# A two-round graph network with a layer-norm stream: six search units moved between the rounds, a split first gate, and a stream that ends in round 2

## The chip, the cores and the metric

The kernel runs on one core of one Trainium2 chip. The metric is the time of one execution in microseconds of device time. Three runs of the kernel before gave 1156.53, 1157.96 and 1158.42 us, a median of 1157.96 us; lower is better.

## The reference, cut to what matters

There are 100,000 nodes of 128 features and 25,000 edges whose destinations are sorted. Two rounds t of a gated message network run over them. The network's weights are small, and only the nodes that are the destination of some edge change.

```python
deg = segment_sum(ones, dst);  has_msg = deg > 0
for t in range(2):
    m = concat([h[src], h[dst]]) @ W_msg[t].T + b_msg[t]
    agg = segment_sum(m, dst)
    gi, gh = agg @ W_ih[t].T + b_ih[t], h @ W_hh[t].T + b_hh[t]
    r = sigmoid(ir + hr);  z = sigmoid(iz + hz);  n = tanh(inn + r * hn)
    h = where(has_msg, (1 - z) * n + z * h, h)
out = layernorm(x + h)
```

For a node without an incoming edge the result is layernorm(2x), which needs no network. The kernel computes that for all 100,000 rows as a stream beside round 1, and then overwrites the rows of the destination nodes.

## The kernel before, in words

**Blocks.** The edges are cut into NB = 49 blocks of 512 slots (four tiles of 128). Step g = 0 to 48 is round 1, block g; step g = 49 to 97 is round 2, block g - 49. In each step TensorE turns the gathered rows of the next block (`turn_src` L513, in round 1 `turn_dst` L522), computes the gates (`gates` L532: nine products of 512 columns in fp32, each recorded as two passes, and three small ones in bf16, into the banks psR, psI, psZ and psN), searches (`find_rows` L579) and turns the new state back (`back` L565). VectorE sums the segments by scans (`scan_src` L898, `scan_dst` L910; in round 2 a product with the degree, `times_deg`, replaces the second), and does `reset_h`, `add_input` L935, `h_minus_n` L942 and `update` L949 and L953. ScalarE does `sigmoid_r` L692, `tanh` L704 and `sigmoid_z` L699. VectorE and ScalarE hand the state to each other several times in a step: `update` of a block needs its `sigmoid_z`, which stands behind `tanh`, which needs `add_input` of the same block.

**The table between the rounds.** Round 2 gathers rows of the state that round 1 left. ScalarE copies each block's turned state into the one buffer `rows` (`evac_rows` L706), SyncE stores it to the table (`rows_store` L332), and GpSimd starts `gather_2` of round 2 only when all 49 stores have landed.

**The search.** A source node's row is its place in the table if it is the destination of some edge, so each source is looked up. The 196 tiles are searched in 66 units of three. A unit is: SyncE loads the sources across all partitions (`src_load` L306, two buffers); ScalarE marks which list heads lie below (`mark_above` L726, two instructions); TensorE takes twelve small products into the bank psV (`find_rows`); ScalarE sums signs (`sum_signs` L738, three instructions, each with the read of its accumulator); VectorE copies the base (`take_base` L1006). After every fourth unit VectorE works out the places (`place` L1016). `search` (L746 for ScalarE, L1037 for VectorE) sums and copies the unit of step g - 1 in step g. Units 0 to 23 lie in the steps 10 to 45 of round 1, about two in three steps; units 24 to 65 lie in the first 42 steps of round 2, one in each.

**The stream.** The 100,000 rows are 98 sub-batches of 128 x 8 rows. A sub-batch is loaded into one of eight ring buffers (`ln_load` L314), measured by VectorE in four instructions (`ln_stats` L983), normalised by ScalarE in eight (`ln_apply` L720) and stored (`ln_store` L320). Once in four sub-batches VectorE works out the coefficients of the four by a chain of 13 small instructions (`ln_root` L990). A load waits until the store of the sub-batch eight before has landed, since it takes that one's buffer. Two sub-batches are measured in each of the steps 0 to 48, the roots stand at the ends of the odd steps, and the two sub-batches after step b's root are applied in the steps that follow. The last four are applied after step 48, between the rounds, and stored there.

**What sets the order.** Every engine runs a list written out by hand. SyncE's list is in order too: a DMA issue that waits holds up every issue behind it. In step b SyncE does `rows_store(b-2)`, `row_load(b+2)`, two `spill` stores, a `src_load`, and then load, store, load, store of the stream. After round 1 the list has `rows_store(47)`, two stream stores, `rows_store(48)` and two more in that order.

**Round 2's end.** `final_row` adds x, `y_stats` and `y_root` give the coefficients, ScalarE applies them (`f_apply` L779) and GpSimd scatters the rows to the output. The scatters start once the whole stream is stored (`OUT_LAG` = 8 blocks late).

Of the kernel before, what the change touches and what calls it, by code (L numbers as in the profile page):

```python
# [13 lines left out]
UNITS_1 = 24  # L14
OUT_LAG = 8
FIRST = 2
# [12 lines left out]
def build(nc, x, src, dst, W_msg, b_msg, W_ih, W_hh, b_ih, b_hh, out):  # L29
# [16 lines left out]
    GUESS = float(0x5f3759df - (1 << 30) - (1 << 22))  # L46
    UNITS = -(-NT // UNIT)
# [3 lines left out]
    UNIT_STEP = [10 + u * 37 // UNITS_1 for u in range(UNITS_1)] + [NB + u for u in range(UNITS - UNITS_1)]  # L51
    UNIT_OF = {g: u for u, g in enumerate(UNIT_STEP)}
    assert len(UNIT_OF) == UNITS and UNIT_STEP[UNITS_1 - 1] < NB - 1 and UNIT_STEP[-1] < 2 * NB - 6

    ctx = ExitStack()
    with ctx:
# [30 lines left out]
        rows = sb("rows", [P, SLOTS])  # L87
# [18 lines left out]
        src_bc = [sb(f"src_bc{k}", [P, UNIT * P]) for k in range(2)]  # L106
# [84 lines left out]
        srcbc_in = sems("srcbc_in", 2)  # L191
# [20 lines left out]
        rows_out = sem("rows_out")  # L212
# [37 lines left out]
        def unit_tiles(u):  # L250
            return range(u * UNIT, min(NT, (u + 1) * UNIT))

# [8 lines left out]
        def _(sp):  # L261
# [44 lines left out]
            def src_load(u):  # L306
                k, t = u % 2, unit_tiles(u)
                n = len(t) * P
                if u >= 2:
                    sp.wait_ge(above_ready, u - 1)  # L310
                sp.dma_start(src_bc[k][:, 0:n], srcf_d[:, t[0] * P:t[0] * P + n].broadcast_to([P, n]))\
                  .then_inc(srcbc_in[k], 16)
# [19 lines left out]
            def rows_store(b):  # L332
                sp.wait_ge(rows_ready, b + 1)
                sp.dma_start(table_rows(0, b), rows[:, :]).then_inc(rows_out, 16)
# [10 lines left out]
            for s in range(2):  # L345
                ln_load(s)
# [4 lines left out]
            src_load(0)  # L351
            src_load(1)

            for b in range(NB + 2):
                if 2 <= b:
                    rows_store(b - 2)
                if b + 2 < NB + 2:
                    row_load(b + 2)
                if b + 1 < NB:
                    spill(b + 1)  # L360
                if b < NB and b in UNIT_OF and UNIT_OF[b] + 2 < UNITS:
                    src_load(UNIT_OF[b] + 2)
                if 2 * b + 2 < SUBS:
                    ln_load(2 * b + 2)
                if b >= 2:
                    ln_store(2 * b - 4)
                if 2 * b + 3 < SUBS:
                    ln_load(2 * b + 3)
                if b >= 2:
                    ln_store(2 * b - 3)  # L370
                if b == NB - 1:
                    sp.wait_ge(deg_out, 8 * 16)
                    deg_load(0)
                    deg_load(1)
# [11 lines left out]
            xd_load(1)  # L386
            for b in range(NB):
# [5 lines left out]
                if u is not None and u + 2 < UNITS:  # L393
                    src_load(u + 2)

        @block.gpsimd
        def _(pool):
# [48 lines left out]
            pool.wait_ge(rows_out, NB * 16)  # L446
# [13 lines left out]
        def _(pe):  # L460
# [103 lines left out]

            def back(g):  # L565
                t, b = divmod(g, NB)
                pe.wait_ge(updated, g + 1)
                if t == 0 and b >= 1:
                    pe.wait_ge(rows_ready, b)
                elif t == 1:  # L570
# [8 lines left out]
            def find_rows(u):  # L579
                pe.wait_ge(above_ready, u + 1)  # L580
                if u >= 1:
                    pe.wait_ge(signs_done, u)
                    pe.wait_ge(base_done, u)
                else:
                    pe.wait_ge(tables_ready, 1)
                for i in range(len(unit_tiles(u))):
                    n = 0
                    for c in range(2):
                        for tab in (hi_tab, lo_tab):
                            last = nc.tensor.matmul(psV[:, i * (P + 1):(i + 1) * (P + 1)],  # L590
# [48 lines left out]
            for g in range(2 * NB):  # L639
# [5 lines left out]
                if g == NB:  # L645
                    pe.wait_ge(w_ready, 2)
                gates(g)
# [6 lines left out]
                if g == LAST:  # L654
                    back(g)
                    turn_src(NB)
# [3 lines left out]
        def _(act):  # L660
# [45 lines left out]
            def evac_rows(b):  # L706
                act.wait_ge(back_done, b + 1)
                if b >= 1:
                    act.wait_ge(rows_out, b * 16)
                nc.scalar.activation(rows[:, :], psH[:, :], ACT.Copy).then_inc(rows_ready, 1)  # L710

            def ln_apply(s, r0, r1):
                if not 0 <= s < SUBS:
                    return
                q, n, v = s // QUAD, sub_p(s), s // QUAD % 2
                if r0 == 0:
                    act.wait_ge(ln_coef, q + 1 if q < QUADS else q + 1 + s % QUAD)
                for r in range(r0, r1):
# [4 lines left out]
                if r1 == SUB:  # L723
                    last.then_inc(ln_done, 1)

            def mark_above(u):  # L726
                n = len(unit_tiles(u)) * P
                act.wait_ge(srcbc_in[u % 2], (u // 2 + 1) * 16)
# [4 lines left out]
                for c in range(2):  # L733
                    last = nc.scalar.activation(above[c][0:rank(c), 0:n], src_bc[u % 2][0:rank(c), 0:n], ACT.Sign,  # L734
# [3 lines left out]
            def sum_signs(u):  # L738
                act.wait_ge(found, u + 1)
                for i, t in enumerate(unit_tiles(u)):  # L740
                    V = psV[:, i * (P + 1):i * (P + 1) + P]
# [18 lines left out]
            for b in range(NB):  # L760
# [3 lines left out]
                ln_apply(2 * b - 4, 0, 4)  # L764
                sigmoid_r(b)
                search(b)
                ln_apply(2 * b - 4, 4, 8)
                ln_apply(2 * b - 3, 0, 2)
                tanh(b)
                ln_apply(2 * b - 3, 2, 6)  # L770
# [3 lines left out]
                ln_apply(2 * b - 3, 6, 8)  # L774
            evac_rows(LAST)
            for s in range(2 * NB - 4, SUBS):
                ln_apply(s, 0, SUB)
# [22 lines left out]
        def _(dve):  # L800
# [177 lines left out]
            def ln_stats(s, pairs):  # L978
                k, n, v = s % LN_RING, sub_p(s), s // QUAD % 2
                if pairs[0] == 0:  # L980
                    dve.wait_ge(ln_in[k], (s // LN_RING + 1) * 16)
                for j in pairs:
                    last = nc.vector.bn_stats(st[v][0:n, s % QUAD * (SUB // 2) + j, :],  # L983
                                              lnbuf[k][0:n, 2 * j:2 * j + 2, :].rearrange("p r f -> p f r"))
                if pairs[-1] == SUB // 2 - 1:
                    last.then_inc(ln_bn, 1)
# [19 lines left out]
            def take_base(u):  # L1006
# [4 lines left out]
                                      psV[:, 0:n * (P + 1)].rearrange("p (a b) -> p a b", b=P + 1)[:, :, P:P + 1])\  # L1011
# [24 lines left out]

            def search(g):  # L1037
                if g - 1 in UNIT_OF:
                    u = UNIT_OF[g - 1]
                    take_base(u)  # L1040
                    if u % BATCH == BATCH - 1 or u == UNITS - 1:
                        place(u // BATCH)
# [54 lines left out]
            for b in range(NB):  # L1097
# [7 lines left out]
                ln_stats(2 * b, range(0, 2))  # L1105
                reset_h(b)
                ln_stats(2 * b, range(2, 4))
                ln_stats(2 * b + 1, range(0, 1))
                add_input(b)
                ln_stats(2 * b + 1, range(1, 3))  # L1110
                h_minus_n(b)
                ln_stats(2 * b + 1, range(3, 4))
                if b % 2 == 1:
                    ln_root(b // 2, 2 * b - 2, 2 * b + 2)
            update(LAST)
            for s in range(QUADS * QUAD, SUBS):
                ln_root(QUADS, s, s + 1)
# [28 lines left out]

            scan_src(NB)
            times_deg(0)
            for b in range(NB):
# [8 lines left out]
                if b >= 2:  # L1158
                    final_row(b - 2)
                    y_stats(b - 2)  # L1160
                reset_h(g)
                if b >= 3 and b % 2 == 1:
                    y_root(m, range(0, 6))
                add_input(g)
                if b >= 3 and b % 2 == 1:
                    y_root(m, range(6, 12))
                h_minus_n(g)
            update(2 * NB - 1)
# [26 lines left out]
```

## Time and profile before

| | us |
|---|---|
| median of three runs | 1157.96 |
| profiled execution | 1157.93 |
| its span | 1156.1 |
| PE busy | 1038.9 |
| DVE busy | 893.1 |
| ACT busy | 764.3 |
| POOL busy | 787.2 |

The span is the time from the first instruction to the last in the profiled execution; the execution's own time is a little longer. Busy time is summed over the span, so it averages stages with different limits: some 50 us of set-up, round 1, the stretch between the rounds, round 2, and the last scatters. PE is TensorE's matmuls, DVE VectorE, ACT ScalarE, POOL GpSimd and SP SyncE.

### The profile page before, as it was taken

Reading aid. Unit: us, or ns where it says so; the run is one execution under the profiler, and the core shown is the slowest. Engines: PE = TensorE matmul, PEld = TensorE weight load, DVE = VectorE, ACT = ScalarE, POOL = GpSimd, SP = SyncE. Lnnn points to the kernel's source line nnn. Section 1 sums busy time; section 2 is a strip of 40 time slices with the busy share of each in tenths; the row PEclk is TensorE's granted clock in tenths of the full one; section 3 lists DMA queues with packets and bytes.
Section 4 is the critical chain, followed back from the end, with each engine's and each line's share of the span. In section 5 each row is a group of like instructions: output and inputs, shape, how many; then the busy total and the mean of one; then the engine's idle time right before and its main releaser. Section 6 shows DMA issues by size and latency. Waiting matters only on the chain.

```text
span 1156.1 us, 15486 instructions
## 1 busy us (share of the span) xinstructions
PE 1038.9 (90%) x3894; PEld 507.4 (44%) x3894; DVE 893.1 (77%) x2176; ACT 764.3 (66%) x1904; POOL 787.2 (68%) x791
## 2 busy tenths in 40 slices
PE   1699899999999999999953999999999999999990
PEld 1344444445444445444421445444445444454430
DVE  2689998888898898888871687777777778777872
ACT  0168679999898999999874455555555555554341
POOL 5767667776766777667005647777777777777775
PEclk9899999989999999999985999999999999999995
DMA  4579899999999999999955444444444444443310
GB/s 110 140 276 328 271 291 344 343 310 336 322 326 327 344 317 348 338 321 329 315 195 164 113 119 134 131 135 131 125 137 128 136 137 127 125 131 110 114 58 33
DMA packets 121671, 246.29 MB, mean 213 GB/s; under 512 B 27887, under 2 KB 52691, under 8 KB 121582
## 3 DMA queue, kind: packets, MB, share of 16 engines
q1 hardware_dynamic: 92206, 193.72, 48.9%
q0 software_dynamic: 25088, 49.87, 15.8%
q10 hardware_dynamic: 4288, 1.71, 0.6%
q8 instruction: 32, 0.52, 0.2%
q14 instruction: 57, 0.47, 0.1%
HBM read 143.84 MB, written 102.93 MB: 213 GB/s over the span
## 4 chain that ended last, share of the span: by engine, by line
PE 44%; DVE 21%; ACT 18%; issue 7%; DMA 6%; SPq 2%; POOL 1%; DVEq 0%; ACTq 0%; POOLq 0%
ACT lnbuf L720 10%; DVE st L983 5%; PE psN L558 4%; PE psR L543 4%; PE psR L545 4%; PE psZ L563 4%; PE psI L560 4%; PE psZ L562 4%; PE psZ L561 4%; PE psI L559 4%; PE psR L547 4%; DMA h_rows<-rows 3%; PE psV L590 2%; DVE aT L906 2%; DVE dhT L915 2%
## 5 line engine op out<-in xcount | busy, mean ns | idle before, releaser
L720 ACT ACTIVATE lnbuf<-lnbuf,small 128x128 f32<-128x128 f32 (+1 forms) x784 | 321.2, 487 | 5.1 <-DVE small L972 4.2
L407 POOL DMA_INDIRECT srcbuf<-h_rows,pos x196 | 195.7, 998 | 126.2 <-issue 121.9
L407 POOL DMA_INDIRECT srcbuf<-in_x,idx x188 | 191.0, 1016 | 95.2 <-issue 54.3
L439 POOL DMA_INDIRECT out_rows<-h,idx x196 | 202.1, 1031 | 73.5 <-issue 58.6
L407 POOL DMA_INDIRECT dstbuf<-in_x,idx x188 | 181.6, 966 | 57.3 <-issue 56.7
L704 ACT ACTIVATE rn<-rn,bias 128x512 f32<-128x512 f32 x98 | 70.8, 722 | 151.4 <-DVE rn L935 151.3
L983 DVE BATCH_NORM_STATS2 st<-lnbuf 128x6 f32<-128x256 f32 x392 | 148.1, 419 | 3.7 <-DMA lnbuf<-in_x 3.7
L692 ACT ACTIVATE rn<-psR,bias 128x512 f32<-128x512 f32 x98 | 66.6, 680 | 106.4 <-PE psR L549 106.4
L906 DVE TENSOR_TENSOR_SCAN aT<-same,aT,psS 128x512 f32<-128x512 bf16 x96 | 122.2, 1273 | 3.2 <-PE psS L519 3.2
L949 DVE TENSOR_TENSOR dd<-zz,dd 128x512 f32<-128x512 f32 x98 | 67.8, 692 | 70.6 <-ACT zz L699 70.5
L559 PE MATMUL psI<-aT,WA 128*128 128x512 f32 x196 | 103.6, 611 | 0.0
L560 PE MATMUL psI<-dhT,WD 128*128 128x512 f32 x196 | 102.0, 602 | 0.0
L545 PE MATMUL psR<-aT,WA 128*128 128x512 f32 x196 | 101.2, 598 | 0.0
L699 ACT ACTIVATE zz<-psZ,bias 128x512 f32<-128x512 f32 x98 | 66.6, 680 | 51.9 <-PE psZ L563 51.9
L547 PE MATMUL psR<-dhT,WD 128*128 128x512 f32 x196 | 100.1, 592 | 0.0
L562 PE MATMUL psZ<-aT,WA 128*128 128x512 f32 x196 | 100.1, 592 | 0.0
L563 PE MATMUL psZ<-dhT,WD 128*128 128x512 f32 x196 | 100.1, 592 | 0.0
L929 DVE SCALAR_TENSOR_TENSOR rn<-psN,bias,rn 128x512 f32<-128x512 f32 x98 | 72.6, 740 | 28.0 <-PE psN L558 27.6
L519 PE MATMUL psS<-idw,srcbuf 128*128 128x128 f32 x392 | 60.4, 277 | 36.5 <-DMA srcbuf<-h_rows,pos 27.0
L784 ACT ACTIVATE h<-h,f_small 128x128 f32<-128x128 f32 x196 | 79.9, 482 | 5.3 <-DVE f_small L972 5.3
L935 DVE TENSOR_TENSOR rn<-rn,psI 128x512 f32<-128x512 f32 x98 | 66.4, 677 | 16.1 <-PE psI L560 15.8
L734 ACT ACTIVATE above<-src_bc,edge_col 128x384 f16<-128x384 f32 (+1 forms) x132 | 73.2, 609 | 0.0
(191 smaller groups left out, 1864.0 us busy)
## 6 DMA issues: line engine op xcount, KB each, us to landing
lnbuf<-in_x SPq DMA_DIRECT2D x97, 512.0 KB, 7.2
out_rows<-lnbuf SPq DMA_DIRECT2D x97, 512.0 KB, 6.6
same<-rows_d SPq DMA_DIRECT2D x98, 128.0 KB
h_rows<-srcbuf SPq DMA_DIRECT2D x49, 256.0 KB, 4.6
xd_spill<-dstbuf SPq DMA_DIRECT2D x49, 256.0 KB, 5.1
h_rows<-rows SPq DMA_DIRECT2D x49, 256.0 KB
deg_rep<-deg_d SPq DMA_DIRECT2D x49, 256.0 KB, 3.3
dstbuf<-xd_spill SPq DMA_DIRECT2D x49, 256.0 KB, 2.8
```

The costliest lines, as they stand in the source:

```text
L407: nc.gpsimd.indirect_dma_start(out=buf[:, tcol(t)], out_offset=None, in_=rows_of, in_offset=bass.IndirectOffsetOnAxis(ap=index(t), axis=0) ...
L439: nc.gpsimd.indirect_dma_start(out=out, out_offset=bass.IndirectOffsetOnAxis(ap=idx[:, 2, c:c + 1], axis=0), in_=h1[:, tcol(c)], in_offset ...
L545: nc.tensor.matmul(psR[:, :], WA[t][:, r_], aT[v][:, :], start=False, stop=False)
L547: nc.tensor.matmul(psR[:, :], WD[t][:, r_], dhT[v][:, :], start=False, stop=False)
L559: nc.tensor.matmul(psI[:, :], WA[t][:, n_], aT[v][:, :], start=False, stop=False)
L560: nc.tensor.matmul(psI[:, :], WD[t][:, n_], dhT[v][:, :], start=False, stop=True).then_inc(i_done, 1)
L562: nc.tensor.matmul(psZ[:, :], WA[t][:, z_], aT[v][:, :], start=False, stop=False)
L563: nc.tensor.matmul(psZ[:, :], WD[t][:, z_], dhT[v][:, :], start=False, stop=True).then_inc(z_done, 1)
L720: last = nc.scalar.activation(lnbuf[s % LN_RING][0:n, r, :], lnbuf[s % LN_RING][0:n, r, :], ACT.Identity, bias=small[v][0:n, 4, c:c + 1], ...
L784: last = nc.scalar.activation(h1[:, c], h1[:, c], ACT.Identity, bias=S[:, 4, o:o + 1], scale=S[:, 3, o:o + 1])
L906: nc.vector.tensor_tensor_scan(aT[v][:, :], same[v][:, :], psS[:, :], aT[1 - v][:, SLOTS - 1:SLOTS] if b >= 1 else 0.0, ALU.mult, ALU.add) ...
L983: last = nc.vector.bn_stats(st[v][0:n, s % QUAD * (SUB // 2) + j, :], lnbuf[k][0:n, 2 * j:2 * j + 2, :].rearrange("p r f -> p f r"))
```

## The change

1. **Search units.** Round 1 keeps 17 units instead of 24, in every second or third step from 10 to 44. Units 17 to 22 (`BETWEEN`) are done between the rounds, and units 23 to 65 in the first 43 steps of round 2. The units between the rounds use the banks psD and psV in turn, so that a unit's products need only wait for the sums of the unit before the last. `src_bc` has three buffers.
2. **The first gate of round 2.** `first_gates(0)` issues nine of the twelve products of step 49 (those that read the state, the degree product and the degree rows) after the last `back` of round 1 and before units 18 to 22; `first_gates(1)` issues the other three, on the gathered sums, in step 49.
3. **The stream.** Sub-batch s is measured in step s*52//98 instead of s//2, so that the stream ends in step 52, in round 2. Two sub-batches are applied per step, in none of the steps 10, 27 and 44, and four in step 52; 88 are applied by the end of step 48, where the kernel before has 94. In SyncE's list `stream(g)` alternates loads for step g + 1 with the stores of step g.
4. **The rows.** `rows` has two buffers, with a semaphore for each, and the last two `rows_store` follow directly on round 1's list on SyncE.

```diff
-UNITS_1 = 24
+UNITS_1 = 17
+UNITS_2 = 6
+MORE = 3
+    STAT_STEP = [s * (NB + MORE) // SUBS for s in range(SUBS)]
+    APPLY_STEP = [STAT_STEP[min(SUBS - 1, s // QUAD * QUAD + QUAD - 1)] + 1 + s % QUAD // 2 for s in range(SUBS)]
...
-        rows = sb("rows", [P, SLOTS])
+        rows = [sb(f"rows{k}", [P, SLOTS]) for k in range(2)]
...
+        def unit_bank(u):
+            return psD if u >= UNITS_1 and (u - UNITS_1) % 2 == 0 else psV
...
+            def stream(g):
+                loads = [s for s in range(SUBS) if STAT_STEP[s] == g + 1]
+                stores = [s for s in range(SUBS) if APPLY_STEP[s] == g]
+                for n in range(max(len(loads), len(stores))):
+                    for s in loads[n:n + 1]:
+                        ln_load(s)
+                    for s in stores[n:n + 1]:
+                        ln_store(s)
...
+                if b in UNIT_OF:
+                    src_load(UNIT_OF[b] + 3)
+                stream(b)
+            rows_store(NB - 2)
+            rows_store(NB - 1)
+            sp.wait_ge(deg_out, 8 * 16)
+            deg_load(0)
+            deg_load(1)
...
             xd_load(0)
             xd_load(1)
+            for u in BETWEEN:
+                src_load(u + 3)
...
+            def first_gates(part):
+                if part == 0:
+                    pe.wait_ge(w_ready, 2)
+                    pe.wait_ge(r_ready, g)
+                    pe.wait_ge(updated, 1)
+                    nc.tensor.matmul(psR[:, :], WH[t][:, 0:P], h, start=True, stop=False)
+                    pe.wait_ge(scanned, g + 1)
+                    nc.tensor.matmul(psR[:, :], WD[t][:, r_], dhT[v][:, :], start=False, stop=False)
...
+                else:
+                    pe.wait_ge(scan_a, g + 1)
+                    nc.tensor.matmul(psR[:, :], WA[t][:, r_], aT[v][:, :], start=False, stop=True).then_inc(r_done, 1)
+                    nc.tensor.matmul(psI[:, :], WA[t][:, n_], aT[v][:, :], start=False, stop=True).then_inc(i_done, 1)
+                    nc.tensor.matmul(psZ[:, :], WA[t][:, z_], aT[v][:, :], start=False, stop=True).then_inc(z_done, 1)
...
                 if g == LAST:
+                    find_rows(BETWEEN[0])
                     back(g)
+                    first_gates(0)
+                    for u in BETWEEN[1:]:
+                        find_rows(u)
                     turn_src(NB)
...
+            mark_above(BETWEEN[0])
             evac_rows(LAST)
-            for s in range(2 * NB - 4, SUBS):
-                ln_apply(s, 0, SUB)
+            for u in BETWEEN[1:]:
+                mark_above(u)
+                sum_signs(u - 1)
+            sum_signs(BETWEEN[-1])
...
                 search(g)
+                ln_apply(g, 0, 4)
                 sigmoid_r(g)
                 if b >= 4:
                     f_apply(b - 4)
+                ln_apply(g, 4, 10)
                 tanh(g)
+                ln_apply(g, 10, None)
                 sigmoid_z(g)
...
+            dve.wait_ge(z_done, NB - 1)
+            times_deg(0)
+            for u in BETWEEN:
+                settle(u)
             scan_src(NB)
-            times_deg(0)
```

## Rows read from the trace of the kernel before

**Rows 1.** Stretches: window, length, PE, PEld, DVE, ACT, POOL, clock, DMA share, GB/s
```profile
163.68:586.34 422.66, 407.23 (x1536) 199.76 (x1535) 371.63 (x884) 391.50 (x991) 276.09 (x280) 0.98 0.95 327
...
596.41:638.26 41.85, 13.37 (x36) 6.51 (x37) 11.12 (x35) 16.55 (x40) 17.60 (x19) 0.59 0.46 147
...
679.20:1070.97 391.77, 391.77 (x1558) 191.56 (x1555) 302.87 (x739) 218.08 (x565) 301.21 (x298) 1.00 0.45 130
```
**Rows 2.** Timeline of ScalarE, start and length: `sigmoid_z`, steps 9, 17-19, 48
```profile
163.97 0.67 ACT L699 ACTIVATE zz<-psZ,bias 128x512 f32<-128x512 f32 x1
...
253.32 0.70 ACT L699 ACTIVATE zz<-psZ,bias 128x512 f32<-128x512 f32 x1
264.66 0.67 ACT L699 ACTIVATE zz<-psZ,bias 128x512 f32<-128x512 f32 x1
274.54 0.67 ACT L699 ACTIVATE zz<-psZ,bias 128x512 f32<-128x512 f32 x1
...
595.74 0.67 ACT L699 ACTIVATE zz<-psZ,bias 128x512 f32<-128x512 f32 x1
```
**Rows 3.** Timeline of VectorE: a root's first instruction, and `update` behind its last
```profile
230.77 0.18 DVE L958 TENSOR_SCALAR small<-st 128x32 f32<-128x32 f32 x1
...
233.55 0.68 DVE L949 TENSOR_TENSOR dd<-zz,dd 128x512 f32<-128x512 f32 x1
```
**Rows 4.** Waits of VectorE: total us, times, longest
```profile
DVE base L1010 <- ACT psV L742: 13.2, 12, 1.1
```
**Rows 5.** Chain of waits near 180 us: one unit's sums and marks on ScalarE
```profile
179.74 1.04 ACT psV L742 x6
180.78 1.01 ACT above L734 x2
```
**Rows 6.** Timeline: a store on SyncE, VectorE's measuring in the next step
```profile
383.63 0.34 SPq L323 DMA_DIRECT2D out_rows<-lnbuf  x1
...
394.73 1.09 DVE L983 BATCH_NORM_STATS2 st<-lnbuf 128x6 f32<-128x256 f32 x3
```
**Rows 7.** Stream loads, 163 to 586 us: who waited for them; issue to landing
```profile
  DVE st L983: 0.2, 1
...
DMA to landing us min/median/max: 6.0/7.3/10.2
```
**Rows 8.** Stream stores, 163 to 586 us: issue to landing
```profile
DMA to landing us min/median/max: 2.9/6.6/9.5
```
**Rows 9.** The page: GB/s by fortieths; an issue's count, KB, us to landing
```profile
GB/s 110 140 276 328 271 291 344 343 310 336 322 326 327 344 317 348 338 321 329 315 195 164 113 119 134 131 135 131 125 137 128 136 137 127 125 131 110 114 58 33
...
dstbuf<-xd_spill SPq DMA_DIRECT2D x49, 256.0 KB, 2.8
```
**Rows 10.** Timeline of ScalarE between the rounds: the last applies
```profile
604.59 12.39 ACT L720 ACTIVATE lnbuf<-lnbuf,small 128x128 f32<-128x128 f32 x32
```
**Rows 11.** Timeline there: SyncE's last rows stored, GpSimd's first gather
```profile
611.24 0.43 SPq L334 DMA_DIRECT2D h_rows<-rows  x1
...
615.17 0.95 POOL L407 DMA_INDIRECT srcbuf<-h_rows,pos  x1 [63.07 <-issue]
```
**Rows 12.** Timeline of TensorE: step 49's first products, its unit, step 50
```profile
628.03 1.92 PE L543 MATMUL psR<-h,WH 128*128 128x512 f32 x2
629.74 1.57 PE L545 MATMUL psR<-aT,WA 128*128 128x512 f32 x2
...
638.10 0.22 PE L590 MATMUL psV<-hi_tab,above 128*128 128x129 f16 x1
...
638.79 0.61 PE L519 MATMUL psS<-idw,srcbuf 128*128 128x128 f32 x4
...
642.36 0.37 PE L555 MATMUL psZ<-degl,WB 6*128 6x512 bf16 x1
...
647.92 0.22 PE L590 MATMUL psV<-hi_tab,above 128*128 128x129 f16 x1
```
**Rows 13.** Timeline of ScalarE, step 49: `tanh`
```profile
636.45 0.72 ACT L704 ACTIVATE rn<-rn,bias 128x512 f32<-128x512 f32 x1 [3.24 <-DVE rn L935]
```

More of the change, by code:

```diff
@@ L105, in build @@
         above = [sb(f"above{c}", [P, UNIT * P], F16) for c in range(2)]
-        src_bc = [sb(f"src_bc{k}", [P, UNIT * P]) for k in range(2)]
+        src_bc = [sb(f"src_bc{k}", [P, UNIT * P]) for k in range(3)]
         hi_tab = [sb(f"hi_tab{c}", [P, P + 1], F16) for c in range(2)]
@@ L344, in _ @@
             spill(0)
-            for s in range(2):
-                ln_load(s)
+            for s in range(SUBS):
+                if STAT_STEP[s] == 0:
+                    ln_load(s)
             for f, d, done in ((f_deg, deg_d, deg_out), (f_idx[2], srcf_d, srcf_out)):
@@ L350, in _ @@
             sp.wait_ge(srcf_out, 2 * 16)
-            src_load(0)
-            src_load(1)
-            for b in range(NB + 2):
+            for u in range(3):
+                src_load(u)
+            for b in range(NB):
                 if 2 <= b:
                     rows_store(b - 2)
-                if b + 2 < NB + 2:
-                    row_load(b + 2)
+                row_load(b + 2)
                 if b + 1 < NB:
                     spill(b + 1)
[L361 to L374, printed above, removed]
+                if b in UNIT_OF:
[6 more added lines that the diff above has]
+            deg_load(1)
             def xd_load(b):
@@ L392, in _ @@
                 u = UNIT_OF.get(NB + b)
-                if u is not None and u + 2 < UNITS:
-                    src_load(u + 2)
+                if u is not None and u + 3 < UNITS:
+                    src_load(u + 3)
+                stream(NB + b)
         @block.gpsimd
@@ L445, in _ @@
                 pool.wait_ge(src_spilled[k], (LAST - k) // RING * 16 + 16)
-            pool.wait_ge(rows_out, NB * 16)
+            for k in range(2):
+                pool.wait_ge(rows_out[k], (LAST - k) // 2 * 16 + 16)
             for b in range(NB):
@@ L567, in back @@
                 pe.wait_ge(updated, g + 1)
[L568 to L570 removed]
+                if t == 0:
+                    if b >= 1:
+                        pe.wait_ge(rows_ready, b)
+                else:
                     pe.wait_ge(rows_ready, NB)
@@ L645, in _ @@
                 if g == NB:
-                    pe.wait_ge(w_ready, 2)
-                gates(g)
+                    first_gates(1)
+                else:
+                    gates(g)
                 if g < 9:
@@ L707, in evac_rows, with ln_apply @@
                 act.wait_ge(back_done, b + 1)
[L708 to L718, printed above, removed]
+                if b >= 2:
+                    act.wait_ge(rows_out[b % 2], b // 2 * 16)
+                nc.scalar.activation(rows[b % 2][:, :], psH[:, :], ACT.Copy).then_inc(rows_ready, 1)
+            def ln_apply(g, i0, i1):
+                for s, r in APPLIES[g][i0:i1]:
+                    q, n, v = s // QUAD, sub_p(s), s // QUAD % 2
+                    if r == 0:
+                        act.wait_ge(ln_coef, q + 1 if q < QUADS else q + 1 + s % QUAD)
                     c = s % QUAD * SUB + r
@@ L733, in mark_above @@
                 for c in range(2):
-                    last = nc.scalar.activation(above[c][0:rank(c), 0:n], src_bc[u % 2][0:rank(c), 0:n], ACT.Sign,
+                    last = nc.scalar.activation(above[c][0:rank(c), 0:n], src_bc[u % 3][0:rank(c), 0:n], ACT.Sign,
                                                 bias=edge_col[0:rank(c), c:c + 1])
```

116 lines of the change are left out of this document (72 added, 44 removed).

## The prediction

> **What bounds the kernel now.** I read the busy time by stretch first. In round 1 no engine and no queue is idle for long: in 422.66 us PE is busy 407.23, ACT 391.50, DVE 371.63, and the DMA share is 0.95 at 327 GB/s. In round 2 PE is busy every microsecond of 391.77 us. In the 41.85 us between the rounds PE does 13.37 us of work at a granted clock of 0.59 [rows 1]. So round 2 pays for each PE instruction, the stretch between pays for a chain of waits, and round 1 needs a closer look.
>
> The timeline of `sigmoid_z` shows its rhythm. From step 9 to step 48 there are 39 intervals in 595.74 - 163.97 = 431.8 us, 11.1 each. Step 18, which follows a root, took 264.66 - 253.32 = 11.3; step 19, which doesn't, took 9.9 [rows 2]. The reason is on DVE: the root's chain runs from 230.77 to `update` at 233.55, 2.8 us [rows 3], and `update`, the scans, `add_input`, `tanh`, four applies and `sigmoid_z` are one ring through DVE and ACT that comes round once a step. ACT's share behind `tanh` hides part of the root; 11.3 - 9.9 = 1.4 us stay. A step without a root before it loses 1.1 us more where it copies a unit's base, since DVE then waits for ACT's sums (12 waits, 13.2 us) [rows 4]. With that, 20 x 11.3 + 12 x 11.0 + 7 x 9.9 = 427.3; the 4.5 us left over I give to the six `place` chains. The ring accounts for round 1; the DMA rate isn't what ends the waits, as DVE waited for stream loads once, 0.2 us [rows 7].
>
> **Round 1, the ring: 11 us less.** Counted from the new step lists for the same 39 steps: 18 follow a root (11.3), 6 others copy a base (11.0), 15 do neither (9.9), and four `place` chains remain (0.75 each): 203.4 + 66.0 + 148.5 + 3.0 = 420.9, so 431.8 - 420.9 = 11 us. The three steps without applies give nothing of their own, as each has a root at its end, which holds `update` anyway. PE's seven units fewer (0.69 us each, 638.10 to 638.79 [rows 12]) lie beside this ring. Bounds: 5 us, if ACT and PE, now nearly as long per step as the ring, each delay it here and there; 14, if all of the base waits went.
>
> **Round 1, the stream's loads: 10 us more.** A load waits for the store of the sub-batch eight before. The old list puts at least a step between them. With 98 sub-batches in 52 steps, the second load of a step follows the first store of the same `stream(g)`, and waits for that very store, for sub-batches 24 to 32, 56 to 64 and 88 to 96 (the even ones). SP stands still meanwhile; behind it wait the second store, `rows_store`, `row_load` and the spills. Up to step 48 that is 13 loads in three stretches.
>
> The first of a stretch comes just in time. The store at 383.63 would let its load go when landed, and the load is wanted by the third instruction of the group at 394.73, so 395.4, 11.8 us later in a step of 10.9 [rows 6]; in the new steps of 9.9 to 11.3 us it is about 10.6. Needed are 6.6 for the store [rows 8], 0.3 to issue, and 3.5 for a load with nothing ahead of it (2.8 for a lone transfer of half the size [rows 9] and 0.7 for the other half at 327 GB/s): 10.4.
>
> The following ones come late by what SP's cycle exceeds the ring's. A step moves 3.6 MB (two loads, two stores, rows, spills, gathers); at 348 GB/s, the best fortieth of the span, that is 10.4 us. Each cycle now has an emptied queue once, for 0.3 us of issue and the start and end of a lone transfer, 2.0 us (2.8 less 0.75 for its bytes) [rows 9]. If gathers fill that hole entirely, nothing is late against the ring's mean of 10.6: 0 us. If nothing fills it, the cycle is 12.7 and ten loads are 2.1 late each: 21 us. The gathers' half megabyte fills part of it, and I take a cycle of 11.6, 1.0 late ten times: 10 us.
>
> The Trainium skill, "DMA: Bandwidth & Descriptors", in the section on the anatomy of one DMA, speaks against this part: each DMA has a fixed cost of about 2.0 us, mostly the wait for the write to be confirmed, and the issuing sequencer does the waiting. By it store and load in series can't overlap their ends, which is the 12.7 us cycle, and the total would be 1173. The rows' 2.0 us agree with the page's size; whether the hole is filled no row here shows.
>
> **Between the rounds: 4 us less.** Today `evac_rows` of the last block waits until 604.1 for the one buffer, just ahead of 32 applies of 12.39 us from 604.59 on [rows 10]; the last `rows_store` stands behind two stream stores and goes at 611.24, and the gather starts at 615.17 [rows 11]. With two buffers and the store ahead of the queue: `sigmoid_z` ends at 596.4, the other copy and two applies take it to 597.6, the mark of unit 17 (1.0 [rows 5]) to 598.6, its products and the turn on a slow PE to 601.4, the copy to 602, the store lands by 606.5. The gather gains 9 us. But it is no longer last. Nine products need `times_deg`, whose `deg_load` stands behind the rows' store on SP: about 607.5. Five of the nine are big ones, 1.71 us each at the low clock (628.03 to 629.74) and half that at the high [rows 12], so they end near 615. Units 18 to 22 follow, each at least 1.04 + 1.01 us of ACT [rows 5] and, on the slow clock, 2.7: 625 to 627.5. Then sums, base, `scan_src` (1.25), a turn and three products of 0.86 to 1.71 each: Z is complete at 630.6 to 636. Today it is at 638.10 [rows 12]. That is 2 to 7.5 us; I take 4, as PE starts cold and its units are short.
>
> A clock row first: with PE mostly waiting the grant was 0.59 [rows 1], and step 49's first big products took 1.71 us, the 1.2 GHz level [rows 12]. The Trainium skill's "TensorE: Matmul & The Clock Gate", in "Why this matters for your kernels", advises against idle gaps so that the clock stays up. If the units keep it at 2.4 GHz, the turn and the three products save 0.6 + 2.6 us and Z comes at 632 at the latest: 1160.
>
> **Round 2, the stream's end: 8 us more.** Steps 49 to 51 have 16 applies each: 6.2 us at 0.387 [rows 10], with 2.05 for the unit [rows 5] and about 1.8 for the gates 10.1, which just fits PE's step (9.8 us from 638.10 to 647.92 [rows 12], and four turns of 0.11 with a `back`). Step 52 has 32, and 22 of them stand between `tanh` and `sigmoid_z`: 8.5 us. In step 49's times `tanh` ends at 637.1 [rows 13]; `sigmoid_z` would end at 646.3, and PE wants it for the next step's first `psZ` product at 642.36 [rows 12]. PE waits 3.9 us at least. Moreover step 51 now holds the two single roots on DVE ahead of `update`, at most 2.8 each [rows 3], and makes `tanh` of step 52 late by some 4. With both, 8; bounds 3.9 and 9.5. Nothing gives this back, PE being the bound. GpSimd's scatters, nearly without a pause in round 2, wait first for `f_apply` of that stretch and shift with it.
>
> **Small terms.** One more unit in round 2: 0.7 us. The third `src_bc` buffer and the `src_load`s behind `xd_load` wait on marks far ahead of their use: 0, at most one load of 3 us between the rounds if a mark waits. Round 2's places come one step later; the gathers run three blocks ahead: 0.
>
> **Sum.** The profiled execution took 1157.93 us, a span of 1156.1 and 1.8 around it, and equals the median of 1157.96. 1157.9 - 11 + 10 - 4 + 8 + 0.7 = 1161.6: about 1162, slower by 0.3%.
>
> **The rivals.**
> - *The late loads are hidden* (other side). The gathers fill the hole in the queue, and the 10 us vanish: 1151.6. It decides at a cycle of 10.6 us. For it: only 0.2 us of waits on loads today [rows 7], stores that land in 2.9 at best [rows 8]. Against it: the 0.95 DMA share [rows 1].
> - *The loads are wholly serial.* 21 in place of 10: 1173. For it the 2.0 us of a lone transfer; against it that a slower step also frees the queue.
> - *The end of the stream is half hidden*, DVE having the time for the roots: 3.9 in place of 8, 1157.5, no change. For it DVE's 302.87 of 391.77 us in round 2 [rows 1]; against it the order `update`, scan, `reset_h`.
> - *The clock stays up*: 1160, above.
>
> **How the numbers follow.** The forecast gets 0.36 (its own range 1158 to 1167), hidden loads 0.32, serial loads 0.13, half hidden end 0.14, the clock 0.05. About 0.2%, 2.3 us, is what a measurement of this kernel can tell from no change. Faster: 0.31 from hidden loads and 0.04 from the half hidden end, 0.35. Same: 0.03 of the forecast, 0.01, 0.07 and 0.02 of the others, 0.13. Slower: the rest, 0.52. The range from 1147 (hidden loads and 5 us from the other bounds) to 1171 leaves out most of the serial case.
>
> **What would show it.** Right: `sigmoid_z` of round 1 alternating near 9.9 and 11.3, but DVE waiting for `lnbuf` loads in steps 12 to 16, 29 to 33 and 46 to 48 by 10 us together; the rows stored near 10 us earlier after the last `sigmoid_z`; PE waiting for `sigmoid_z` of step 52 by 8 us; 43 steps with a unit in round 2. Wrong: no such load waits, or round 1 unchanged without them; the Z products of step 49 as late as today.

## The result and the profile after

The changed kernel takes 1182.62 us (median of four runs, 1181.06 to 1183.51) against 1158.19 for the kernel before beside it: a ratio of 1.0209, 95% interval 1.0193 to 1.0226. The forecast was 1162 with a range of 1147 to 1171; the sign was the likelier one of the forecast, the size was missed. The profiled execution took 1182.09 us, its span is 1180.3. PE is busy 1057.7 us (18.8 more), DVE 892.5, ACT 764.4 and POOL 786.3, these three as before.

The ends of `sigmoid_z`, read as in [rows 2], put the 24 us where they arose:

| stretch | before, us | after, us | difference | forecast |
|---|---|---|---|---|
| round 1, step 9 to 48 | 431.77 | 441.99 | +10.2 | -1 (-11 and +10) |
| step 48 to 49 | 42.59 | 45.38 | +2.8 | -4 |
| step 49 to 53 | 40.54 | 51.56 | +11.0 | +8 |
| step 53 to 97 | 445.63 | 446.33 | +0.7 | +0.7 |

First the stretches of the changed kernel (columns as in [rows 1]): round 1, the stretch between, the stream's end, round 2 behind it; and out of round 1 steps 28 to 34, a stretch with late loads, and steps 35 to 41, one without.

```profile
163.94:605.94 442.00, 413.07 (x1471) 199.77 (x1469) 367.65 (x852) 367.92 (x908) 275.10 (x279) 0.97 0.90 302
605.94:651.31 45.37, 29.30 (x129) 15.66 (x129) 13.04 (x38) 23.77 (x74) 23.60 (x25) 0.65 0.56 176
651.31:693.43 42.12, 32.93 (x123) 15.64 (x123) 31.27 (x101) 36.47 (x99) 11.95 (x12) 0.91 0.66 202
702.87:1094.00 391.13, 391.13 (x1562) 191.71 (x1561) 302.35 (x738) 219.82 (x573) 301.10 (x296) 1.00 0.46 130
...
365.20:454.76 89.56, 80.76 (x287) 38.99 (x285) 68.12 (x165) 69.67 (x177) 55.04 (x58) 0.94 0.86 284
454.76:530.71 75.95, 72.98 (x267) 35.56 (x267) 66.98 (x152) 69.34 (x172) 54.98 (x57) 1.00 0.97 327
```

Seven late steps take 89.56 us, the seven after them 75.95. The late ones move fewer bytes a second, 284 GB/s at a share of 0.86 against 327 at 0.97: the queues are not fuller there, they stand empty more often. The waits over the whole span (us in total, times, longest) name what DVE and PE stand for; in [rows 7] the first of them was 0.2 us, and 25.5 of its 26.5 us fall in steps 13 to 48 here:

```profile
DVE st L1040 <- DMA lnbuf<-in_x: 26.5, 11, 4.0
DVE dhT L980 <- DMA deg_rep<-deg_d: 8.9, 1, 8.9
PE psZ L574 <- ACT zz L753: 33.5, 24, 7.2
```

Where the late loads come from is seen in SyncE's timeline of steps 30 to 32 (start, length of the issue), which answers [rows 6]:

```profile
393.61 0.43 SPq L335 DMA_DIRECT2D out_rows<-lnbuf  x1
...
399.11 0.33 SPq L330 DMA_DIRECT2D lnbuf<-in_x  x1
399.48 0.72 SPq L335 DMA_DIRECT2D out_rows<-lnbuf  x1
406.13 0.33 SPq L330 DMA_DIRECT2D lnbuf<-in_x  x1
406.51 0.43 SPq L335 DMA_DIRECT2D out_rows<-lnbuf  x1
...
412.00 0.55 SPq L330 DMA_DIRECT2D lnbuf<-in_x  x1
412.59 0.49 SPq L335 DMA_DIRECT2D out_rows<-lnbuf  x1
420.02 0.33 SPq L330 DMA_DIRECT2D lnbuf<-in_x  x1
420.39 0.45 SPq L335 DMA_DIRECT2D out_rows<-lnbuf  x1
```

Each load goes 5.5 to 7.4 us after the stream store issued just ahead of it, when that has landed. It is not one load of a step that waits in this way, as the forecast had it, but both: the second (406.13, 420.02) for the first store of its step, the first (399.11, 412.00) for the second store of the step before, which went late for the same reason. SP's cycle, from second load to second load, is 13.9 us there.

Between the rounds, the timeline of SyncE, VectorE, GpSimd, TensorE and ScalarE (answering [rows 10 to 13]):

```profile
609.65 1.91 SPq L346 DMA_DIRECT2D h_rows<-rows  x2
611.61 2.53 SPq L316 DMA_DIRECT2D deg_rep<-deg_d  x2
...
617.78 0.69 DVE L980 TENSOR_TENSOR dhT<-deg_rep,h 128x512 f32<-128x512 f32 x1 [8.92 <-DMA deg_rep<-deg_d]
...
618.10 1.19 POOL L425 DMA_INDIRECT srcbuf<-h_rows,pos  x1 [55.39 <-DMA h_rows<-rows]
...
618.53 2.07 PE L594 MATMUL psR<-dhT,WD 128*128 128x512 f32 x2 [6.23 <-DVE dhT L980]
...
627.20 1.34 PE L605 MATMUL psZ<-dhT,WD 128*128 128x512 f32 x2
638.80 1.06 PE L538 MATMUL psS<-idw,srcbuf 128*128 128x128 f32 x4
641.71 1.09 PE L538 MATMUL psS<-idw,srcbuf 128*128 128x128 f32 x4 [1.85 <-DVE aT L963]
...
645.45 1.02 PE L610 MATMUL psZ<-aT,WA 128*128 128x512 f32 x2
...
629.32 1.12 ACT L786 ACTIVATE above<-src_bc,edge_col 128x384 f16<-128x384 f32 x2 [16.06 <-PE psV L639]
...
648.33 2.41 ACT L772 ACTIVATE lnbuf<-lnbuf,small 128x128 f32<-128x128 f32 x6
650.64 0.67 ACT L753 ACTIVATE zz<-psZ,bias 128x512 f32<-128x512 f32 x1
```

The last rows are stored at 611.25 (the second of the two issues), 5.3 us after the last `sigmoid_z` (605.94); in [rows 11] it was 14.8 us. But the deg load stands behind them on SP and lands near 617.7; DVE waits 8.9 us for it and TensorE 6.2 for DVE; ScalarE's third mark waits 16.1 for unit 18's products, which stand behind the nine on TensorE. The gathered rows, on their way from 618.10, aren't turned before 638.80. Z is complete at 646.5, and `sigmoid_z` starts 4.2 us later, since the applies of step 49 stand ahead of it, six of them behind `tanh`.

The stream's end is step 52, the timeline of ScalarE, VectorE and TensorE (the second line answers [rows 3]):

```profile
673.50 0.67 ACT L753 ACTIVATE zz<-psZ,bias 128x512 f32<-128x512 f32 x1
676.65 0.68 DVE L1006 TENSOR_TENSOR dd<-zz,dd 128x512 f32<-128x512 f32 x1
683.68 0.72 ACT L758 ACTIVATE rn<-rn,bias 128x512 f32<-128x512 f32 x1 [2.54 <-DVE rn L992]
684.31 8.55 ACT L772 ACTIVATE lnbuf<-lnbuf,small 128x128 f32<-128x128 f32 x22
692.77 0.67 ACT L753 ACTIVATE zz<-psZ,bias 128x512 f32<-128x512 f32 x1
...
693.49 0.60 PE L574 MATMUL psZ<-degl,WB 6*128 6x512 bf16 x1 [7.16 <-ACT zz L753]
694.02 2.08 PE L577 MATMUL psN<-h,WH 128*128 128x512 f32 x2
```

`update` of step 51 starts 2.5 us after its `sigmoid_z` ended (674.17), behind the two roots; that of step 52 starts at once. After TensorE's wait of 7.16 us the next pair of passes takes 2.08 us; in [rows 12] such a pair takes 1.92 at 1.2 GHz.

### The profile page after: what moved, and what is told of

It is laid out like the page before. It is cut to its first block, busy times and chain, and to the rows that moved or that the text cites. A ratio compares the mean times of both kernels' runs of the same rounds, so it can differ in the third digit from the quotient of the medians.

```text
span 1180.3 us, 15485 instructions
## 1 busy us (share of the span) xinstructions
PE 1057.7 (90%) x3894; PEld 515.2 (44%) x3894; DVE 892.5 (76%) x2176; ACT 764.4 (65%) x1904; POOL 786.3 (67%) x791
## 4 chain that ended last, share of the span: by engine, by line
PE 42%; DVE 23%; DMA 13%; ACT 10%; issue 7%; SPq 3%; POOL 1%; DVEq 0%; ACTq 0%; POOLq 0%
DMA out_rows<-lnbuf 9%; ACT lnbuf L772 5%; DVE st L1040 5%; PE psN L577 4%; PE psI L579 3%; PE psI L578 3%; PE psZ L580 3%; PE psZ L582 3%; PE psZ L581 3%; PE psR L562 3%; PE psR L564 3%; PE psR L566 3%; DVE aT L963 3%; DVE dhT L972 2%; DVE rn L992 2%
## 5 line engine op out<-in xcount | busy, mean ns | idle before, releaser
L425 POOL DMA_INDIRECT srcbuf<-in_x,idx x188 | 187.9, 999 | 108.1 <-issue 55.0
L1040 DVE BATCH_NORM_STATS2 st<-lnbuf 128x6 f32<-128x256 f32 x392 | 148.6, 418 | 26.8 <-DMA lnbuf<-in_x 26.5
L578 PE MATMUL psI<-aT,WA 128*128 128x512 f32 x194 | 106.2, 631 | 0.0
L579 PE MATMUL psI<-dhT,WD 128*128 128x512 f32 x194 | 104.7, 623 | 0.0
L786 ACT ACTIVATE above<-src_bc,edge_col 128x384 f16<-128x384 f32 (+1 forms) x132 | 73.1, 608 | 16.7 <-PE psV L639 16.1
```

What stands on the lines that cost most here:

```text
L425: nc.gpsimd.indirect_dma_start(out=buf[:, tcol(t)], out_offset=None, in_=rows_of, in_offset=bass.IndirectOffsetOnAxis(ap=index(t), axis=0) ...
L578: nc.tensor.matmul(psI[:, :], WA[t][:, n_], aT[v][:, :], start=False, stop=False)
L579: nc.tensor.matmul(psI[:, :], WD[t][:, n_], dhT[v][:, :], start=False, stop=True).then_inc(i_done, 1)
```

## The experiments

Three sets of four, each beside the kernel before. The first set undoes one suspected cost at a time.

**Nine stream buffers.**

```diff
-LN_RING = 8
+LN_RING = 9
-        rows = [sb(f"rows{k}", [P, SLOTS]) for k in range(2)]
+        rows = [sb("rows", [P, SLOTS]), deg_rep[1]]
...
             deg_load(0)
+            sp.wait_ge(rows_out[1], NB // 2 * 16)
             deg_load(1)
```

> Changed kernel with nine stream buffers in place of eight (the second rows buffer lies over the idle second deg_rep buffer, whose load then waits for the last odd rows store). No load then needs a store of its own step. Theory A (the loads that stand behind a store just issued cost round 1 the 26.5 us that DVE waited for lnbuf loads): the waits go, sigmoid_z of step 9 to step 48 takes 414 to 420 us instead of 442.0, the whole about 1157 (1154 to 1162). Rival B (the bytes of two loads and two stores a step are too many for the queues, whatever waits for what): the waits move to other steps or other loads, the 39 steps stay above 430 us, the whole above 1172.

Measured: 1154.5 us, ratio 0.9974 (0.9965 to 0.9984); step 9 to 48 in 417.25 us. Of these waits two are left, both ahead of step 9 (at 51 and 65 us):

```profile
DVE st L1041 <- DMA lnbuf<-in_x: 3.6, 2, 1.8
```

Theory A. The same bytes in the same steps, without a load that waits for a store just issued, take 24.7 us less in round 1 and 28 in all. That one buffer turns the changed kernel from slower into slightly faster.

**Stores ahead of loads.**

```diff
-                for n in range(max(len(loads), len(stores))):
-                    for s in loads[n:n + 1]:
-                        ln_load(s)
-                    for s in stores[n:n + 1]:
-                        ln_store(s)
+                for s in stores:
+                    ln_store(s)
+                for s in loads:
+                    ln_load(s)
```

> Changed kernel, eight buffers, but SP issues a step's stores ahead of its loads: store, store, load, load instead of load, store, load, store. In the late stretches a step then stands still for one store's landing and not for two. Theory A (the price is SP's serial waits, two of 5 to 6 us in each late step): half of the 26.5 us or more comes back, the whole 1163 to 1170. Rival B (the queues' bytes set the price): within 3 us of the changed kernel, 1180 to 1185. Rival C (the loads come later, as they now stand behind the applies of their step): slower than the changed kernel, above 1186.

Measured: 1265.36 us, ratio 1.0923 (1.0904 to 1.0942). Rival C, and far beyond it:

```profile
DVE st L1039 <- DMA lnbuf<-in_x: 109.8, 61, 5.1
```

A store on SP waits for the applies of its step, and now both loads of every step wait behind it: 61 waits instead of 11, and step 9 to 48 in 509.55 us. Here what SP's list holds ahead of a load weighs more than what the load itself waits for.

**The last three sub-batches one step apart.**

```diff
+    APPLY_STEP[-3:] = [APPLY_STEP[-4] + k for k in (1, 2, 3)]
     STEPS = APPLY_STEP[-1] + 1
```

> Changed kernel with the last three sub-batches applied one step apart (steps 53, 54, 55) instead of all in step 52, which keeps 8 applies of its 32. Theory A (the 22 applies between tanh and sigmoid_z of step 52 are the stall): PE's wait of 7.2 us and the half-speed products behind it go, steps 49 to 53 shrink by 8 to 11 us, the whole 1172 to 1175. Rival B (the two single roots at the end of step 51 hold update and make tanh of step 52 late by themselves): 3 to 4 us only, the whole near 1179, with PE still waiting 3 us or more for sigmoid_z of step 52.

Measured: 1194.73 us, ratio 1.0303 (1.0276 to 1.0330), 12 us slower than the changed kernel; neither theory. The steps 49 to 53 shrink as A says, from 51.56 to 42.28 us (step 52 from 19.26 to 10.79: the two roots still hold `update` for 2.5 us there, but with no applies between `tanh` and `sigmoid_z` only some 0.5 us of it shows). But step 53 to 97 grows from 446.33 to 464.90. GpSimd's timeline, and TensorE's waits, show why:

```profile
716.09 1.12 POOL L458 DMA_INDIRECT out_rows<-h,idx  x1 [38.97 <-DMA out_rows<-lnbuf]
...
PE psS L539 <- DMA srcbuf<-h_rows,pos: 10.6, 12, 3.4
```

The first scatter waits for the stream's last store and goes at 716.09 instead of 698.52. GpSimd, which needs 10.5 us for a block (four gathers and four scatters of 1.0 and 0.3 us between them), can't make that up against steps of 10.24 us, and TensorE waits twelve times for gathered rows, 10.6 us together; the changed kernel has no such wait.

**The deg loads in step 45.**

```diff
-            sp.wait_ge(deg_out, 8 * 16)
-            deg_load(0)
-            deg_load(1)
...
+                if b == NB - 4:
+                    sp.wait_ge(deg_out, 8 * 16)
+                    deg_load(0)
+                    deg_load(1)
```

> Changed kernel with the two deg loads of round 2's first blocks issued in step 45, ahead of the last rows stores and not behind them. Theory A (times_deg, which waited 8.9 us for the load, starts the nine products and all units behind them): the nine products begin about 7 us earlier and Z of step 49 is complete 5 to 8 us earlier; 1175 to 1178. Rival B (the stretch ends with the units' chain of marks, products and sums on a slow clock, or with the gather of the first rows): under 2 us, 1180 to 1184.

Measured: 1173.24 us, ratio 1.0125 (1.0108 to 1.0142). `times_deg` waits for nothing:

```profile
611.31 0.68 DVE L981 TENSOR_TENSOR dhT<-deg_rep,h 128x512 f32<-128x512 f32 x1
...
620.00 1.02 PE L606 MATMUL psZ<-dhT,WD 128*128 128x512 f32 x2
```

Theory A, and more than it said: step 48 to 49 falls by 10.1 us to 35.32. The last of the nine products takes 1.02 us in place of 1.34, and before it three pairs that took 1.9 to 2.1 now take 1.0 to 1.1: TensorE no longer waits 6.2 us ahead of them, and its granted clock over the stretch is 0.74 in place of 0.65.

The second set undoes parts of the change, and puts mends together.

**The stream's old schedule, the rest of the change kept.**

```diff
-MORE = 3
+MORE = 0
...
                 sum_signs(u - 1)
+                if u == BETWEEN[1]:
+                    ln_apply(NB, 0, None)
...
```

> Changed kernel with the stream's old schedule (two sub-batches a step, none in round 2; the 32 applies that are left over stand between the rounds, behind the sums of unit 17), so only the units, the second rows buffer and the split first gates stay changed. Theory A (the stream's end costs steps 49 to 53 some 15 us in all, the late loads 26 and more in round 1, and seven units fewer are worth only some 5 us of its ring): round 1 (sigmoid_z of step 9 to 48) about 426, between the rounds 41 to 45, then 10.2 a step at once; the whole 1150 to 1157. Rival B (the longer schedule of the stream gave the ring its gain, not the units): round 1 stays at 430 to 432, the whole 1157 to 1161.

Measured: 1150.63 us, ratio 0.9939 (0.9924 to 0.9954); round 1 in 426.36 us, step 48 to 49 in 40.60, then 10.2 a step. Theory A. The units, the second rows buffer and the split gates together are a gain of 7.5 us; the stream's longer schedule took it and 24 more.

**The first gates whole.**

```diff
-                    first_gates(0)
                     for u in BETWEEN[1:]:
...
                 if g == NB:
-                    first_gates(1)
-                else:
-                    gates(g)
+                    pe.wait_ge(w_ready, 2)
+                gates(g)
```

> Changed kernel with the first gates of round 2 whole again behind the gather; the units 18 to 22 then stand right behind the last back on PE. Theory A (the split is what makes the stretch long: nine cold products that wait for the deg load stand ahead of the units, so these begin at 629 and not at 611): the stretch from sigmoid_z of step 48 to that of step 49 falls from 45.4 to 38 to 41, the whole 1174 to 1179. Rival B (the split saves what it was written for, the products behind the gather; and the units wait for the deg load on DVE anyway, where the base copies stand behind times_deg): 45 to 50 us, the whole 1182 to 1188.

Measured: 1177.38 us, ratio 1.0171 (1.0155 to 1.0187); step 48 to 49 in 39.81. Theory A: as long as the nine products wait for the deg load, the split costs 5.6 us. With the deg loads early the split stretch came to 35.32; the whole gates with an early deg load were not tried.

**The old schedule with the deg loads early.** The two edits above in one kernel.

> The kernel with the stream's old schedule, and the deg loads in step 45. Theory A (as with the longer schedule, the deg load is what the units stand behind): another 5 to 9 us less than without it, 1143 to 1150. Rival B (the 32 applies, 12.4 us on ACT among the units' marks and sums, now set the end of the stretch): 0 to 4 us less.

Measured: 1149.91 us, ratio 0.9930 (0.9917 to 0.9944), 0.7 less than without. Rival B: the chain of waits that ends the stretch (39.55 us) now runs through the 32 applies among the marks, 12.4 us from 599.09 on.

**Three mends together.** Nine buffers, the first deg load early, and

```diff
+    APPLY_STEP[-2:] = [APPLY_STEP[-3] + 1] * 2
     STEPS = APPLY_STEP[-1] + 1
```

> Changed kernel with three mends together: nine stream buffers, the deg load of round 2's first block in step 45, and the stream's tail of step 52 halved (the last two sub-batches in step 53; not three steps, so that the last store lands before the first scatter). Theory A (the terms are separate and add: 28 for the loads, 9 for the deg load, some 6 for half of the tail): 1137 to 1142, below the kernel before by 16 or more. Rival B (GpSimd, which needs 10.5 us for a block of gathers and scatters in round 2 against PE's 10.24, becomes the end's bound as soon as PE gains): 1143 to 1150, with PE waiting for src rows somewhere in round 2.

Measured: 1147.93 us, ratio 0.9907 (0.9892 to 0.9922). Rival B. Round 1 is 416.56, step 48 to 49 is 35.43, step 49 to 55 is 6.2 us less than in the changed kernel; of these 41.5 us only 34.7 arrive. The timelines of GpSimd and TensorE:

```profile
667.90 1.02 POOL L460 DMA_INDIRECT out_rows<-h,idx  x1 [26.85 <-issue]
...
1053.02 0.66 PE L541 MATMUL psS<-idw,srcbuf 128*128 128x128 f32 x4 [0.49 <-DMA srcbuf<-h_rows,pos]
1063.36 0.66 PE L541 MATMUL psS<-idw,srcbuf 128*128 128x128 f32 x4 [0.57 <-DMA srcbuf<-h_rows,pos]
```

The first scatter went 30.6 us earlier than in the changed kernel, `sigmoid_z` of step 53 38.4 us earlier (664.50 against 702.87): in each of the steps 92 to 96 TensorE waits 0.5 to 0.8 us for rows, and step 91 to 97 takes 61.32 in place of 57.08.

The third set asks whether GpSimd really holds the end, and goes on from there.

**Without the fourth scatter of each block.**

```diff
-                for t in range(TILES):
+                for t in range(TILES - 1):
                     c = b * TILES + t
```

> The kernel with the three mends, without the fourth scatter of each block: a quarter of the first EP output rows keep the stream's values. Theory A (GpSimd holds PE back in the last steps of round 2): sigmoid_z of step 60 to step 97, 379.75 us, goes back to 374.6 as in the changed kernel, the whole falls by 5 to 8 us to 1140 to 1143. Rival B (PE alone sets round 2): those steps as they are, the whole 1146 to 1148.

This kernel leaves a quarter of the destination rows with the stream's values; it only serves to time GpSimd. Measured: 1137.30 us, ratio 0.9825 (0.9808 to 0.9841). Step 60 to 97 is back at 374.62. Theory A; the fall of 10.6 is more than the 5 to 8 expected, as the scatters behind the last step are fewer too (32.6 us from the last `sigmoid_z` to the end before, 28.3 now).

**The stream one and two steps shorter, with the three mends.**

```diff
-MORE = 3
+MORE = 2
```

> The kernel with the three mends, and the stream one step shorter (98 sub-batches in 51 steps, last applies in step 52). Theory A (round 2's end comes some 479 us after the first scatter, as GpSimd is as long as PE there; in the kernel with the three mends the last stream store, landed at 667.5, held the first scatter until 667.9): the first scatter now waits for f_apply only, goes near 661, and the whole is 1140 to 1144. Rival B (the last store is not what sets the end, PE is): 1146 to 1149, whenever the first scatter goes.

Measured: 1144.77 us, ratio 0.9888 (0.9872 to 0.9905), between the two theories, 0.8 us above the range of A. The first scatter now waits for `f_apply` and goes at 664.35, 3.6 us earlier, as A says, and the last steps are back at their old length. But round 1 takes 424.73, 8.2 us more than with the longer schedule, so the gain is smaller than it could be.

The second of the two:

```diff
-MORE = 3
+MORE = 1
```

> As before it, the stream two steps shorter (50 steps, last applies in step 51). Theory A (once the stores are out of the way, f_apply of the first pair holds the first scatter, and a further step changes nothing there; round 2 has one step less with 16 applies, 1.2 us, round 1 a few applies more): within 2 us of the kernel with 51 steps. Rival B (the longer list of the stream is what gave the ring its 9 us): 2 to 5 us slower than that.

Measured: 1140.74 us, ratio 0.9854 (0.9837 to 0.9870), neither theory: 4 us faster than with 51 steps, not within 2 and not slower. Round 1 is the same (424.47); step 49 to 53 is 39.20 in place of 41.98, and the first scatter follows that:

```profile
659.12 1.02 POOL L460 DMA_INDIRECT out_rows<-h,idx  x1 [10.88 <-ACT h L841]
```

**Four units between the rounds.**

```diff
-UNITS_1 = 17
-UNITS_2 = 6
+UNITS_1 = 19
+UNITS_2 = 4
```

> The kernel with 51 stream steps, and four units between the rounds, 19 in round 1 (17 and 6 before). Theory A (with the deg load early the stretch ends with ACT's marks and sums, 1.12 + 1.13 us a unit): the stretch between the rounds, 35.4 us, loses 3 to 4.5; round 1 takes up to 2.2 more for two base copies; the whole 1 to 4 us less. Rival B (the gather of the first rows is what the stretch ends with, then): 0 to 2 us more.

Measured: 1140.07 us, ratio 0.9848 (0.9831 to 0.9864), the lowest median with all the scatters, 4.7 less than with six units (and 0.7 below the kernel with 50 steps, too little to rank the two). Theory A, and more than it said: step 48 to 49 falls from 35.16 to 29.32, round 1 grows by 1.1. Now TensorE does wait for gathered rows there, 2.4 and 3.6 us:

```profile
609.70 1.12 PE L541 MATMUL psS<-idw,srcbuf 128*128 128x128 f32 x4 [2.37 <-DMA srcbuf<-h_rows,pos]
```

So the changed kernel with nine buffers, an early deg load, a halved tail, a stream of 51 steps and four units between the rounds beats both kernels: 1.5% below the one before. Four units were not tried with the stream of 50 steps.

## Why the prediction was wrong, step by step

The sum of the forecast was 1161.6, the result 1182.6. Of these 21.0 us the late loads are 14.7, the stretch between the rounds 6.8 and the stream's end 3.0; the ring gave 3.5 more than forecast.

**The loads behind stores: the step that failed.** The mechanism and the place were right (sub-batches 24 to 32, 56 to 64 and 88 to 96; DVE waits in those steps alone, 25.5 us in ten waits up to step 48). The size was not: +10, with 21 as the upper bound, became 24.7, shown by the ninth buffer. DVE waited ten times, as counted (with some luck: twice in step 16, not at all in step 47), but 2.55 us on average; I had taken 1.0 and bounded it by 2.1. That bound came from a cycle of 12.7 us, the bytes' time of 10.4 with one emptied queue a step. The seven late steps took 89.56 / 7 = 12.8 us each, and SP's cycle in the worst of them 13.9, at 284 GB/s: not bytes plus a hole, but two landings in a row. I had let the first load of a late step find its store landed; it doesn't, once the step before was late. The rival of wholly serial loads, 1173, was the nearest in kind, and it too counted one wait a step. The Trainium skill's "DMA: Bandwidth & Descriptors", in the section on the anatomy of one DMA, describes a DMA issued by GpSimd; it has the issuing sequencer do the waiting and puts the fixed cost near 2.0 us. The stores here are SyncE's. The trace agrees on who waits; a stream store of 512 KB took 5.5 to 7.4 us to land in these rows, with spills and gathers beside it, and it is this measured landing that the chain pays.

**The ring: mechanism right, 14.5 instead of 11, its bound being 14.** With the waits gone round 1 took 417.25. The plain count of the forecast, 18 x 11.3 + 6 x 11.0 + 15 x 9.9 = 417.9, hits it; the 3.0 us added for `place` chains don't show in it. Three other lists agree: by the same prices 426.2 for the old schedule with 17 units (measured 426.36), 425.9 for 51 steps (424.73) and 424.8 for 50 (424.47); the list with 19 units, 428.1, is 2.3 off (425.81). What made up the 4.5 us in the kernel before that I put down to `place` stays open. By this count the gain is not in the longer schedule as such but in units that fall where a root holds `update` anyway (6 other base copies, against 11 to 14 in the other lists). With the three mends, going from 52 to 51 stream steps adds 8.0 us by the count, and 8.2 were measured.

**Between the rounds: the deg load was priced right, what hangs on it was not.** It landed 11.8 us after the last `sigmoid_z` (forecast 11.1), and the rows went 9.5 us earlier, as said; the gather gained 6.6 and not 9, and nothing waited for it. But the nine products ended 22.6 us after it and not 18.6, nearly all at half speed. What follows them took 17.9 us, within the forecast's 15.6 to 21, so that Z was complete 1.2 us sooner than before and not 4. Then the 16 applies of step 49, which I had set against a steady step, stood in front of `sigmoid_z`: 4.2 us more. -4 became +2.8. And 10 us of the stretch hung on the deg load's place in SP's list, as its move to step 45 showed; I had costed that load without asking what it would be worth elsewhere.

**The stream's end: 11 instead of 8.** TensorE waited 7.16 us for `sigmoid_z` of step 52 (forecast 8). What the forecast missed is in steps 50 and 51, which took 1.4 us each more than 16 applies "just fitting" allowed. Both of its reasons show in step 52: the roots of step 51 held `update` for 2.5 us, and the 22 applies stood behind the `tanh` that this made late. The roots' share can't be read off the spread applies, where the hold was as long and cost 0.5 us because nothing stood behind `tanh`. With the three mends steps 52 and 53 have 16 applies each: step 52, behind the roots, took 13.09 us, step 53 took 11.50 (VectorE's other work differs a little too). How much of the 7.16 us is the roots' no run shows by itself.

**"PE being the bound" of round 2 is half the truth.** From the first scatter to the end of the span pass 479.9 us in the kernel before, 481.8 after, 481.0 with nine buffers, 478.6 with the three mends, 476.6 with the spread tail and 480.6 with 50 steps. GpSimd is as long as PE there, so a gain of PE's in round 2 counts only if the first scatter, held by `f_apply` or by the stream's last store, comes earlier by as much. The one more unit cost 0.7 us, as forecast.

## What to carry to other kernels

When a ring of buffers is rescheduled, list for each load the store that it waits for and what stands between them in the issuing queue: a load right behind its own store pays a full landing, and in an in-order queue that lateness makes the next load do so too. Price such a chain by the landings seen in series, not by bytes. Before spending a gain on one bound engine, find the second engine of the same length, and what starts it.

## What was not expected of the hardware

Two serial landings a step, 5.5 to 7.4 us each, lowered the core's DMA rate from 327 to 284 GB/s: a core can wait for its queues while they carry less. GpSimd's indirect transfers of 128 rows cost about 1.0 us of the engine each and 0.3 between, so eight a block make 10.5 us, a bound in round 2 that its busy share of 67% over the span doesn't show. TensorE's pairs of passes took about 1.9 to 2.1 us right after waits of 6 and 7 us (and 1.92 at 642.59, after a row of waits of 1.3 to 1.9 us), and 1.02 at full speed; the granted clock was 0.65 and 0.91 in the two stretches against 1.00 in steady round 2, the levels being 1.2 and 2.4 GHz.
